# Two seams of a fused transformer layer: who sums the last rows, and in what order VectorE combines its blocks

### What does this kernel compute?

```python
# per core: x is 8192 x 1024, 16 heads of 64, 256 features, 8 experts, DFF = 4096
q, k, v = (LN(x) @ W + b for W, b in ((Wq, bq), (Wk, bk), (Wv, bv)))
qp, kp = exp(q @ wq_feat), exp(k @ wk_feat)            # per head
att = (qp @ (kp.T @ v)) / (qp @ kp.sum(axis=0) + 1e-6)
x1 = x + att @ Wproj + bproj
y = LN(x1)
e = argmax(y.mean(axis=0) @ Wr + br)                   # one expert for the sequence
h = relu(y @ W1[e] + b1[e])
out = x1 + h @ W2[e] + b2[e]
```

### Which lines change?

The last 256 rows of y are no longer added up by GpSimd: TensorE multiplies the last two blocks of normalised rows, as bf16 weights, with a bf16 column of ones and adds this to the sums of `ysum` in PSUM. The combinations of the first y tile, and the first step of the second, go behind the indices in VectorE's program; the other three steps of the second go behind the first unit's first addition. Products 1 and 2 of the first FFN wait for the gathered block alone, and the wait for combined blocks moves to product 6. The first x1 tile is asked for ahead of the last store of h, in two halves with semaphores of their own; the next two tiles wait for fewer stores. The four steps of the first h tile go between the combinations of W2's blocks 12 to 15, some of which are moved one unit earlier, and additions wait for b2 by halves of a tile.

```diff
@@ -436,10 +438,19 @@
         def ldx1(g):
             if g >= 3:
                 sp.wait_ge(s_ost[g % 3], 32 * (g // 3))
+            elif g == 0:
+
+                sp.wait_ge(s_h11, NU1)
+                sp.wait_ge(s_h12, NU1 - 1)
+                sp.wait_ge(s_h22, NU1 - 1)
+                sp.dma_start(out=o_t[0][:, 0:D], in_=x1_scr[0:128, :]).then_inc(s_ldx1[0], 16)
+                sp.dma_start(out=o_t[0][:, D:2 * D], in_=x1_scr[128:256, :]
+                             ).then_inc(s_ldx1t, 16)
+                return
             else:
                 sp.wait_ge(s_relu, 3 * NU1)
                 sp.wait_ge(s_h21, NU1)
-                for r in range(3):
+                for r in ((0,) if g == 1 else (1, 2)):
                     sp.wait_ge(s_hst[r], 16 * ((NU1 - 1 - r) // 3 + 1))
             sp.dma_start(out=subs(o_t[g % 3]), in_=tok(x1_scr, g, 256)
                          ).then_inc(s_ldx1[g % 3], 16)
@@ -453,13 +464,14 @@
             if u == POS[NTP - 2, 15] + 1:
                 ldh0(0)
                 ldh1(0)
+            if u == NU1 - 1:
+                ldx1(0)
             sp.wait_ge(s_relu, min(3 * (u + 1) + 1, 3 * NU1))
             sp.wait_ge(s_h21, u + 1)
             sp.dma_start(out=h_scr[4 * k:4 * k + 4, :, 512 * j:512 * j + 512]
                          .rearrange("g p x -> p g x"),
                          in_=hst[u % 3].rearrange("p (g x) -> p g x", x=512)
                          ).then_inc(s_hst[u % 3], 16)
-        ldx1(0)
         ldh0(1)
         for g in range(NU2):
             if g + 1 < NU2:
@@ -556,6 +568,10 @@
                 if 2 <= T < NH - 4 and i == 4:
                     ln_rstd(T + 4)
 
+
+        for b in range(2):
+            act.wait_ge(s_yst[b], 16 * (NH // 2))
+            act.wait_ge(s_x1st[b], 16 * (NH // 2))
         act.wait_ge(s_gb1, 16)
         for q in range(NU1 + 1):
             if q < NU1:
@@ -780,6 +796,7 @@
         statsA(1, range(4))
         ln_nmr(0)
         ln_nmr(1)
+        dve.memset(onesb[:, :], 1.0)
         for b in range(2):
             dve.memset(V[b][:, :, :, 64:65], 1.0).then_inc(s_ms, 1)
         statsA(2, range(4))
@@ -860,9 +877,6 @@
                 i_c = dve.tensor_tensor(yt4[b], b21, yt2[b], ALU.subtract)
             i_c.then_inc(s_ycomb, 1)
 
-        for step in range(4):
-            y_combine(0, step)
-
 
 
         prod = dsc[:, 0:64].rearrange("p (e c) -> p e c", c=8)
@@ -896,7 +910,8 @@
                           ).then_inc(s_idx, 1)
 
         for step in range(4):
-            y_combine(1, step)
+            y_combine(0, step)
+        y_combine(1, 0)
 
         dve.wait_ge(s_yst[0], 16 * (NH // 2))
         dve.wait_ge(s_yst[1], 16 * (NH // 2))
@@ -980,6 +995,9 @@
                 h_relu(u, 1, 1, s_h22)
             if q < NU1:
                 h_relu(q, 0, 0, s_h11)
+                if q == 0:
+                    for step in range(1, 4):
+                        y_combine(1, step)
                 for j in range(1, 16):
                     if q == POS[0, j] - 1:
                         w1_combine(j)
@@ -989,8 +1007,8 @@
                 if POS[NTP - 1, 0] - 2 <= q < POS[NTP - 1, 0]:
                     for step in range(2):
                         y_combine(NTP - 1, 2 * (q - POS[NTP - 1, 0] + 2) + step)
-                for j in range(16):
-                    if q == POS[NTP - 1, j] + 4:
+                for j in range(13):
+                    if q == POS[NTP - 1, j] + (4 if j < 10 else 3):
                         w2_combine(j)
             if q >= 1:
                 dve.wait_ge(s_p[3], u + 1)
@@ -998,9 +1016,12 @@
                 h_sum(u, 0, 1, bY[u % 2], snB[u % 2], s_h12)
                 h_relu(u, 0, 1, s_h12)
         h_combine(0, 0)
-        for j in range(16):
-            if POS[NTP - 1, j] + 4 >= NU1:
-                w2_combine(j)
+        h_combine(0, 1)
+        w2_combine(13)
+        h_combine(0, 2)
+        h_combine(0, 3)
+        w2_combine(14)
+        w2_combine(15)
 
         def o_add(g, t, c, bank, s_out):
             cols = slice(t * D + c * 512, t * D + c * 512 + 512)
@@ -1010,15 +1031,18 @@
         for q in range(NU2 + 1):
             u = q - 1
             if q < NU2:
-                dve.wait_ge(s_b2, 2 * (q + 1))
+                dve.wait_ge(s_b2, 2 * q + 1)
                 dve.wait_ge(s_q[1], q + 1)
                 o_add(q, 0, 0, bX[q % 2], s_oA)
-                h_combine(q, 1)
+                if q >= 1:
+                    h_combine(q, 1)
                 dve.wait_ge(s_q[2], q + 1)
                 dve.wait_ge(s_oA, q + 1)
                 o_add(q, 0, 0, bZ[q % 2], s_o11)
-                h_combine(q, 2)
+                if q >= 1:
+                    h_combine(q, 2)
             if q >= 1:
+                dve.wait_ge(s_b2, 2 * (u + 1))
                 dve.wait_ge(s_q[4], u + 1)
                 o_add(u, 1, 0, bX[u % 2], s_o21)
             if q < NU2:
@@ -1029,9 +1053,11 @@
                 dve.wait_ge(s_oB, u + 1)
                 o_add(u, 0, 1, bY[u % 2], s_o12)
             if q < NU2:
-                h_combine(q, 3)
+                if q >= 1:
+                    h_combine(q, 3)
                 if q + 1 < NU2:
                     h_combine(q + 1, 0)
+                dve.wait_ge(s_b2, 2 * (q + 1))
                 dve.wait_ge(s_q[7], q + 1)
                 o_add(q, 1, 1, bX[q % 2], s_oC)
                 dve.wait_ge(s_q[5], q + 1)
@@ -1208,11 +1234,18 @@
                     attention(f - 1)
 
         pe.wait_ge(s_exp, 2 * FB)
-        pe.wait_ge(s_ysum, 2 * NH)
+        pe.wait_ge(s_ysum, 2 * (NH - 1))
         pe.wait_ge(s_ms, 5)
         for c in range(8):
             i_r = pe.matmul(PF[:, c:c + 1], ysum[:, c * 128:(c + 1) * 128], onesf[:, 0:1],
-                            start=(c == 0), stop=True, skip_group_check=True)
+                            start=(c == 0), stop=False, skip_group_check=True)
+
+        for t in range(2):
+            pe.wait_ge(s_ap[1], 2 * (NH - 1) + t + 1)
+            for c in range(8):
+                i_r = pe.matmul(PF[:, c:c + 1],
+                                xn[1][:, t * D + c * 128:t * D + c * 128 + 128], onesb[:, :],
+                                start=False, stop=(t == 1), skip_group_check=True)
         i_r.then_inc(s_rpe, 1)
         pe.wait_ge(s_c12[0], 4 * NG)
         pe.wait_ge(s_c21[0], 4 * NG)
@@ -1234,9 +1267,9 @@
                 k, j = U1[q]
                 b = k % 2
                 if k == 0:
-                    pe.wait_ge(s_wcomb, j + 1)
+                    pe.wait_ge(s_gw1[j % 4], 16 * (j // 4 + 1))
                 if j == 0:
-                    pe.wait_ge(s_ycomb, 4 * (k + 1))
+                    pe.wait_ge(s_ldy[b], 64 * (k // 2 + 1))
                 if q >= 2:
                     pe.wait_ge(s_h21, q - 1)
                 group1(bX[q % 2], True, w1b[j][:, 0:4, 0:128], yraw[b][:, 0:4, 0:512], s_p[1])
@@ -1250,6 +1283,10 @@
                 group1(bX[u % 2], False, w1b[ju][:, 4:8, 128:256], yt4[bu], s_p[4])
             if q < NU1:
                 pe.wait_ge(s_snA, q + 1)
+                if k == 0:
+                    pe.wait_ge(s_wcomb, j + 1)
+                if j == 0:
+                    pe.wait_ge(s_ycomb, 4 * (k + 1))
                 group1(bX[q % 2], False, w1s2[:, j, :, :], yt2[b], s_p[6])
             if q >= 1:
                 pe.wait_ge(s_h22, u + 1)
@@ -1373,7 +1410,7 @@
         for T in range(35, T_END + 1):
             if T - 35 < NH:
                 preadd(T - 35)
-            if 0 <= T - 37 < NH:
+            if 0 <= T - 37 < NH - 1:
                 sum_y(T - 37)
 
         pool.wait_ge(s_idx, 1)
@@ -1406,6 +1443,8 @@
         for g in range(NU2):
             pool.wait_ge(s_ldx1[g % 3], 16 * (g // 3 + 1))
             for t in range(2):
+                if g == 0 and t == 1:
+                    pool.wait_ge(s_ldx1t, 16)
                 pool.tensor_tensor(o_t[g % 3][:, t * D:(t + 1) * D],
                                    o_t[g % 3][:, t * D:(t + 1) * D], b2rep, ALU.add
                                    ).then_inc(s_b2, 1)
```

More of the change, by code:

```diff
@@ L81, in build_program @@
     b1sel = sb("b1sel", [128, 32], F32)
+    onesb = sb("onesb", [128, 1], BF16)
     idxw = sb("idxw", [128, 1], I32)
@@ L242, in build_program @@
     s_ldx1 = [sem(f"s_ldx1{i}") for i in range(3)]
+    s_ldx1t = sem("s_ldx1_second_rows")
     s_b2 = sem("s_b2_added")
```

### What does the profiler show before the change?

How to read it: one execution, slowest core, us unless ns; L and a number is a source line. 1 busy time by engine, 2 the same in 40 slices (tenths; PEclk the granted TensorE clock), 3 DMA queues, 4 the chain that set the end, 5 groups by cost and what they waited for, 6 DMA issues and landing times.

```text
span 2997.1 us, 54601 instructions; the slowest of 8 cores (2985.8 to 2997.2 us)
## 1 busy us (share of the span) xinstructions
PE 2751.0 (92%) x18322; PEld 1524.1 (51%) x18322; DVE 1535.0 (51%) x3097; ACT 1142.2 (38%) x1541; POOL 546.6 (18%) x298
## 2 busy tenths in 40 slices
PE   1999999987888888885999999999969999999999
PEld 1566666656666666652444444444424444444444
DVE  3665666544555655555565554555543333333333
ACT  1566666655555555552444444444410000000000
POOL 1111111002444344343100000000011112221111
PEclk9999999999999999998999999999989999999999
DMA  9655555364767777758835334444655555554443
GB/s 196 163 135 135 134 135 134 93 131 124 201 177 195 191 185 191 193 162 170 175 93 140 100 101 117 113 120 109 154 154 179 179 181 176 177 174 169 169 169 126
DMA packets 346267, 458.42 MB, mean 153 GB/s; under 512 B 210176, under 2 KB 275984, under 8 KB 333712
## 3 DMA queue, kind: packets, MB, share of 16 engines
q1 hardware_dynamic: 327552, 395.41, 47.2%
q0 software_dynamic: 9232, 25.97, 5.7%
q10 hardware_dynamic: 9216, 33.56, 2.8%
HBM read 249.64 MB, written 180.36 MB: 143 GB/s over the span
## 4 chain that ended last, share of the span: by engine, by line
PE 79%; DVE 6%; ACT 5%; issue 4%; DMA 3%; SPq 1%; POOL 0%; DVEq 0%; ACTq 0%; POOLq 0%
PE pc L1228 20%; PE pc L1267 11%; PE pc L1275 11%; PE pc L1167 9%; PE pc L1159 6%; PE pc L1185 6%; ACT arena L500 4%; PE pf L1055 4%; PE pa L1275 4%; PE pa L1228 3%; PE pf L1097 3%; DMA hscr<-arena 2%; DVE bnst L619 1%; PE pa L1117 1%; PE pa L1076 1%
## 5 line engine op out<-in xcount | busy, mean ns | idle before, releaser
L1228 PE MATMUL pc<-arena 128*128 128x512 bf16 x3072 | 688.5, 380 | 19.6 <-DVE arena L916 14.8
L500 ACT ACTIVATE arena<-pf 128x1024 bf16<-128x1024 f32 x512 | 524.2, 1024 | 360.9 <-PE pf L1097 196.6
L1228 PEld LDWEIGHTS pc<-arena 128*128 128x128 bf16 x3072 | 301.1, 98 | 386.0 <-issue 27.6
L1167 PE MATMUL pc<-arena 128*128 128x256 bf16 x3584 | 435.7, 274 | 64.5 <-DVE arena L649 63.5
L1167 PEld LDWEIGHTS pc<-arena 128*128 128x128 bf16 x3584 | 351.4, 98 | 135.2 <-issue 68.3
L1267 PE MATMUL pc<-arena 128*128 128x512 bf16 x1536 | 343.5, 380 | 17.1 <-DVE arena L960 16.1
L1007 DVE SCALAR_TENSOR_TENSOR arena<-pc,arena 128x512 f32<-128x512 f32 x192 | 132.8, 692 | 433.5 <-PE pc L1267 268.0
L1275 PE MATMUL pc<-arena 128*128 128x512 bf16 x1536 | 342.4, 379 | 2.2 <-DMA arena<-w,idxw 1.8
L922 DVE SCALAR_TENSOR_TENSOR arena<-pc,arena 128x512 bf16<-128x512 f32 x256 | 176.9, 691 | 250.9 <-ACT arena L586 158.2
L1409 POOL TENSOR_TENSOR arena<-arena,ctxT 128x1024 f32<-128x1024 f32 x64 | 149.8, 2360 | 612.6 <-DMA arena<-x1scr 612.6
L1267 PEld LDWEIGHTS pc<-arena 128*128 128x128 bf16 x1536 | 150.5, 98 | 199.9 <-issue 19.9
(11 more groups left out here) (96 smaller groups left out, 2756.8 us busy)
## 6 DMA issues: line engine op xcount, KB each, us to landing
arena<-x SPq DMA_DIRECT2D x64, 1024.0 KB, 7.5
hscr<-arena SPq DMA_DIRECT2D x128, 512.0 KB, 3.0
arena<-hscr SPq DMA_DIRECT2D x64, 1024.0 KB, 5.7
x1scr<-arena SPq DMA_DIRECT2D x32, 1024.0 KB, 5.0
arena<-x1scr SPq DMA_DIRECT2D x32, 1024.0 KB, 9.4
out<-arena ACTq DMA_DIRECT2D x64, 512.0 KB, 4.8
xqscr<-arena SPq DMA_DIRECT2D x16, 1792.0 KB, 8.6
arena<-xqscr SPq DMA_DIRECT2D x16, 1792.0 KB, 11.4
```

What stands on the lines that cost most here:

```text
L500: act.activation(qk[f % 4], PF[:, :], AF.Exp).then_inc(s_exp, 1)
L1167: i_m = pe.matmul(bank[:, jj * 256:(jj + 1) * 256], wt[:, dc, c:c + 128], xt[:, dc, :], start=(first and dc == 0 and jj == 0), stop=(dc == ...
L1228: i_m = pe.matmul(bank, wt[:, dc, :], mv[:, dc, :], start=(first and dc == 0), stop=(dc == 3), skip_group_check=True)
```

### How fast was the old version?

| what | before |
|---|---|
| time, median of 3 runs | 3000.2 us (2998.02 to 3000.22) |
| profiled execution | 2998.93 us; span of the slowest core 2997.2 us |
| spans of the eight cores | 2985.8 to 2997.2 us, granted clock 0.988 to 0.990 |
| TensorE (PE) busy | 2751.0 us, 92% |
| VectorE (DVE), ScalarE (ACT), GpSimd (POOL) busy | 51%, 38%, 18% |
| chain that ended last, by engine | PE 79%, DVE 6%, ACT 5%, issue 4%, DMA 3% |

### What was predicted before the run?

TensorE, busy 92% of the span, was taken as the bound, so only its stops at two seams could give time. 13 us at each makes 26, less 4 for contention: -22 us, 2978 us, range 2970 to 2988.

### Did it help?

The edit saved 0.5% of the run time.

| | before | after |
|---|---|---|
| time, median | 3000.2 us | 2984.67 us |
| ratio, 95% interval | | 0.995 (0.9938 to 0.9963) |
| span of the slowest core in the profile | 2997.2 us | 2982.8 us |
| mean span of the eight cores | 2991.4 us | 2975.9 us |

The kernel became faster by 0.5%, 15.5 us on the medians and as much on the mean of the cores' spans. The prediction had 2978 us and a range of 2970 to 2988.

The account below looks back on a forecast made before the run.

Parts of the forecast that it names:

- Sums on TensorE: First seam: router's sums end about 1 us behind ScalarE's last rows, so indices and first W1 gather come 7.8 us sooner.
- W1's combinations off the path: First seam: the first FFN product no longer needs W1's combinations (1405.49 to 1407.75), saving 2.2 us more.
- 4 us aside for contention at both seams together: Both seams: 4 us lost as x1 and second h tile meet W2 gathers, and first W1 gather meets attention's last stores.
- Later waits for W1's combinations: Within the first FFN product: of 15.9 us of later waits on that line, 3 us counted as gone.
- "about 3 us" left behind the last W2 block: Second seam: only the last W2 block's four combinations and one addition remain, about 3 us; the seam gains 13 us.
- Contention at the second seam: Second seam: x1 and second h tile move while last W2 blocks are gathered; part of 4 us set for both seams.
- The way to a slower kernel that the prediction named: First W1 and last W2 gathers each held up 12 us, plus 3 us VectorE waits: 3003 us; chance of slower 0.03.

### Why was the prediction right in direction and range, and 7 us too generous?

The main cause of the gain: TensorE stands still for 8.2 us less at the seam between attention and the first FFN product (28.5 to 20.3 us, mean of the cores) and for 7.6 us less at the seam between the two FFN products (25.9 to 18.3). At the first, TensorE's own summing of the last 256 rows is the main part: it has the expert's first W1 block asked for 6.8 us sooner, and with GpSimd summing those rows again the stop was 25.1 us. At the second, h's combinations no longer stand behind x1's transfer and additions: from the landing of the last W2 block to the first matmul on them it was 16.1 us, and is 6.5. How that gain divides between x1 asked for sooner, the new order of VectorE's steps and the waits by halves was not tried. With the first seam's edits alone the kernel took 0.9965 of the time before, with the second's alone 0.9978, and with both 0.995.

**Sums on TensorE, forecast 7.8 us: right.** The way from the last output projection to the gather's issue fell by 8.2 us, from 20.0 to 11.8. With GpSimd summing the last rows again it was 18.6, so 6.8 us are the sums and 1.4 us are y's combinations no longer running beside GpSimd's additions. The forecast had the size, and put all of it down to the sums.

**W1's combinations off the path, forecast 2.2 us: right, and eaten at once.** TensorE now starts the first FFN product on the landing of W1's first block, but the way from the gather's issue to the first matmul stayed at 8.5 us, since the gather is now under way beside the last stores of x1 and y. With those stores moved away it was 6.6 us. The forecast had set 4 us aside for contention at both seams together; it was 2 us at each.

**Later waits for W1's combinations, forecast 3 us: too large.** The forecast took them from one core, where the later waits came to 5.2 us. On the mean of the eight cores TensorE waited 3.0 us within the first product for W1's combinations before and 1.1 us after, and all its idle time there fell by 1.5 us, from 6.7 to 5.2 us (4.7 to 5.2 in the five kernels with both seams changed), as waits for VectorE's additions grew from 1.7 to 2.1 us. The product itself took 2.2 us less, but cores differ by some 10 us there, so one profile of each does not fix that size: with the second seam's edits alone it took 785.0 us, before 783.4, and with both seams changed 780.4 to 781.2.

**Second seam, "about 3 us" left behind the last W2 block: this is the term that was mis-sized.** The forecast left VectorE's four combinations of that block and one addition on the path, at about 3 us from the block's landing to the first matmul on h's combinations. That way took 6.5 us, because x1 that lands sooner lets GpSimd add b2 sooner, just while VectorE combines the last blocks: steps of 0.42 us became 2.38 to 2.40 us. With b2 left off that tile the way was 2.9 us and the seam 15.0 us instead of 18.3. The prediction listed GpSimd's addition as part of the old chain and forgot that, moved, it would run beside VectorE. The Trainium skill, "SBUF — State Buffer", section "SBUF: two separate sides", says that VectorE and GpSimd share a pair of ports as an exclusive lock, that a VectorE operation with two SBUF inputs needs it against a GpSimd operation that reads SBUF, and that the one that comes second blocks until the other's instruction is done. This trace agrees: the step of 2.38 us ends 0.3 us behind the addition of 2.39 us.

**Contention at the second seam, right in size, only half right in what does it.** The last W2 block lands 2.0 us later behind the first product's end (9.8 to 11.8). The forecast named x1 and the second h tile. With the second h tile and the second x1 tile held back until the block had landed it was still 11.8, so those two are not the cause. The first x1 tile is the new transfer that moves during that gather (1.9 MB on the queue of the other transfers in place of 1.0); whether its amount or its place ahead of the last store costs the time is open.

**Outside the sum.** The last output projection matmul came 2.2 us later in the profile of the changed kernel (1382.0 against 1379.8, mean of the cores), ahead of all that the change moves. The kernel with the second seam's edits alone lies at 1380.9, the others at 1380.9 to 1381.3; no run shows a cause, and a scatter of the profiles of this size is not excluded.

The sum, then: forecast 26 less 4 is 22 us; measured 8.2, 2.2 and 7.6 are 18.0 us; the 3.6 us of the collision of GpSimd and VectorE make up nearly all of the difference, and the 2.2 us ahead of the seams and 0.3 us behind them take it to the 15.5 us that were measured. The way to a slower kernel that the prediction named, both gathers held up by 12 us, did not come true: contention cost them 2 us each.

### What carries over to other kernels?

A transfer or an addition that is moved forward should be looked at with its new neighbours: the trace before tells how long it takes where it stood, not beside what will now run with it. At a seam, ask which of VectorE and GpSimd will work on SBUF at the same moment; an addition off the path held up steps on it for longer than the steps themselves take. And when a wait is taken off in front of a transfer, part of the old quiet was what made the transfer quick.

### What did the runs show of the hardware that was not expected?

- VectorE's bf16 step on 128x512 elements with two SBUF inputs takes 0.42 us, and 2.38 to 2.40 us beside a GpSimd addition of 2.34 to 2.39 us. The other way round, GpSimd's two additions take 4.38 us alone and 5.99 us beside y's combinations.
- A gather of one W1 block lands 1.9 us later when other transfers run beside it, 1.17 MB on one core (8.5 us from issue to the first matmul, against 6.6 without the last stores of x1 and y). The Trainium skill, "DMA: Bandwidth & Descriptors", section "Queues, rings and completion order", says that a DMA engine goes round between the queues that have work; this trace fits it, with 446 packets of another queue in the stretch of the gather after the change and none before, though it was not read in what order an engine served the two.
- Eight bf16 matmuls with one column take 0.35 us in all. Sixteen in f32 take 1.92 us where TensorE had stood still for 1.94 us before them, and 3.54 us where it had stood still for 11.35 us.
